# First stage with a ring of single PSUM banks, the causal mask as a matrix product, and a new order of events

### Which function is being tuned?

```python
    mod = (_silu(L0_c) @ L0_wmod).reshape(L0_c.shape[0], 6, 1, -1)
    ...
    h = _layernorm(x, axis=-1) * (1 + ca) + sa
    x = x + ga * _L0_attn_ref(h, ...)
    h = _layernorm(x, axis=-1) * (1 + cb) + sb
    x = x + gb * _L0_ffn_ref(h, L0_ffn_weight, L0_ffn_scale_weight, L0_ffn_bias)
    ...
    # inside _L0_attn_ref
        q = _rmsnorm(q, q_norm_scale)
        k = _rmsnorm(k, k_norm_scale)
        q = _apply_rope(q, cos, sin) * head_scale
        k = _apply_rope(k, cos, sin)
        logits = jnp.einsum('btgrh,bsgh->bgrts', qg, k, preferred_element_type=jnp.float32) * head_scale
        causal = pos[:, None] >= pos[None, :]
        logits = jnp.where(causal[None, None, None, :, :], logits, jnp.finfo(jnp.float32).min)
        probs = jax.nn.softmax(logits, axis=-1).astype(jnp.float16)
        out = jnp.einsum('bgrts,bsgh->btgrh', probs, v)
        return out @ wo.astype(jnp.float16) + bo.astype(jnp.float16)
```

### What does the change do?

It acts on the front stage alone. The ring has eight single banks in place of four pairs; the events of scores with few columns (the "s" events of the first two query tiles, the "st" events of the last two key tiles) hold both heads in one bank, as do kt, qt, q2, pv and at, and all others hold two. In "st" the mask is added to the diagonal block by a product of `later_key` with the identity, as "s" did already, and GpSimd's triangle is gone. One "pv" event covers all four heads of a group, so its reciprocal and product on VectorE are half as many and twice as large. `probs` has three places by pairs of heads in place of two, without the unused columns. Five of the six subtractions that make the low parts of `h_parts` go from VectorE to GpSimd. The scaling of the maximum is a tensor_tensor with a constant tile in place of a tensor_scalar. The order of events is another, in all its tables.

```diff
+PROB_RING = 3
+POOL_LOWS = (("A low", 0), ("A low", 1), ("A low", 2), ("B low", 0), ("B low", 1))
...
-INTERLEAVE = "ONNNOONONONNONNNOOOOO"
+LATE_AT = 1
+INTERLEAVE = "ONNNOONONNNOOONNNOOO"
+BANKS = 8
+def width(ev):
+    kind = ev[0]
+    if kind in ("s", "st"):
+        return 2 if (ev[2] if kind == "s" else TB - 1 - ev[3]) >= 2 else 1
+    return 2 if kind in ("gb", "xt", "pj", "out", "ta", "ff", "tb", "kq") else 1
+def ring_places(ring):
+    at_bank, counts, holder = 0, [0] * BANKS, [None] * BANKS
+    first, turn, before = {}, {}, {}
+    for ev in ring:
+        if ev == ("kq",) or at_bank + width(ev) > BANKS:
+            at_bank = 0
+        own = range(at_bank, at_bank + width(ev))
+        counts[at_bank] += 1
+        first[ev], turn[ev] = at_bank, counts[at_bank]
+        before[ev] = sorted({holder[i] for i in own} - {None}, key=ring.index)
+        for i in own:
+            holder[i] = ev
+        at_bank = (at_bank + width(ev)) % BANKS
+    return first, turn, before
...
-        own = ([("q2", g)] + [("st", g, 0, j) for j in range(2)] + late + [("st", g, 0, 2), ("st", g, 0, 3)]
-               + [("st", g, 1, j) for j in range(TB)] + [("pv", g, 0)])
-        late = [("pv", g, 1)]
+        own = [("q2", g)] + [("st", g, pr, j) for pr in range(2) for j in range(TB)]
+        own[LATE_AT:LATE_AT] = late
+        late = [("pv", g)]
...
-        probs = n.sb("probs", [P, 2, TB, 2, S], F16)
+        probs = n.sb("probs", [P, PROB_RING, first_col[TB]], F16)
...
         def banks(ev):
-            s = place[ev] % SLOTS
-            return ps[:, 2 * s:2 * s + 2, :]
+            return ps[:, first_bank[ev]:first_bank[ev] + width(ev), :]
+        def halves(ev):
+            return banks(ev) if width(ev) == 2 else banks(ev).rearrange("p a (h n) -> p (a h) n", h=2)
...
-                    m, out = place[ev], banks(ev)
-                    if m >= SLOTS:
-                        emptied(pe, ring[m - SLOTS])
+                    out = halves(ev) if kind in ("s", "st") else banks(ev)
+                    for before in held_before[ev]:
+                        emptied(pe, before)
...
                         for h in range(2):
-                            last = nc.tensor.matmul(out[:, h, 0:S - j * P], kt[:, gg % G0, 2 * pr + h, j * P:(j + 1) * P],
-                                                    qt2[:, gg % G0, j * P:S], start=True, stop=True)
+                            nc.tensor.matmul(out[:, h, 0:S - j * P], kt[:, gg % G0, 2 * pr + h, j * P:(j + 1) * P],
+                                             qt2[:, gg % G0, j * P:S], start=True, stop=False)
+                            last = nc.tensor.matmul(out[:, h, 0:P], t["later_key"][:, :], t["identb"][:, :], start=False,
+                                                    stop=True)
...
-                        pe.wait_ge(masked, 2 * gg + pr + 1)
...
+                        for pr in range(2):
+                            pe.wait_ge(exp_done, number[("st", gg, pr, TB - 1)])
...
-                        if j == 0 and gg:
-                            filled(act, ("pv", gg - 1, pr))
+                        before = 2 * gg + pr - PROB_RING
+                        if j == 0 and before >= 0:
+                            filled(act, ("pv", before // 2))
...
-                            nc.vector.tensor_scalar(qa[:, b % 2, :, R0 * g:R0 * (g + 1), D0], top[:, :, R0 * g:R0 * (g + 1)],
-                                                    -1.0 / SHIFT, None, ALU.mult).then_inc(shift_set, 1)
+                            nc.vector.tensor_tensor(qa[:, b % 2, :, R0 * g:R0 * (g + 1), D0], top[:, :, R0 * g:R0 * (g + 1)],
+                                                    by_shift[:, :, :], ALU.mult).then_inc(shift_set, 1)
...
-                        nc.vector.reciprocal(rden[:, pr, :, :], o[:, :, :, D0]).then_inc(rden_done, 1)
+                        nc.vector.reciprocal(rden[:, :, :], o[:, :, :, D0]).then_inc(rden_done, 1)
...
-                    elif kind in ("A low", "B low"):
+                    elif kind in ("A low", "B low") and ev not in POOL_LOWS:
...
-                    elif kind == "st" and ev[3] == TB - 1:
-                        _, gg, pr, _ = ev
-                        pool.wait_ge(exp_done, number[ev])
-                        tri = probs[:, pr, :, :, 0:P]
-                        nc.gpsimd.affine_select(out=tri, in_=tri, compare_op=ALU.is_ge, fill=0.0, base=0,
-                                                pattern=[[0, TB], [0, 2], [1, P]], channel_multiplier=-1).then_inc(masked, 1)
+                    elif ev in POOL_LOWS:
+                        b = ev[1]
+                        high, low = (a_high, a_low) if kind == "A low" else (b_high, b_low)
+                        cols = slice(b * S, (b + 1) * S)
+                        pool.wait_ge(high, b + 1)
+                        nc.gpsimd.tensor_tensor(hp[:, 1, :, cols], ht[:, :, :], hp[:, 0, :, cols].bitcast(F32),
+                                                ALU.subtract).then_inc(low, 1)
```

More of the change, by code:

```diff
@@ L86 @@
 RING0 = ("mod", "gb", "xt", "pj", "kt", "qt", "s", "q2", "st", "pv", "at", "out", "ta", "ff", "tb", "kq")
[L89 to L94, removed]
@@ L95 @@
-FIRST_AT = {"dec10": (0, 0), "diag0": (0, 8), "dec11": (0, 11), "dec12": (0, 14), "dec13": (0, 16), "dec14": (1, 7),
-            "dec15": (1, 8), "gb0": (2, 3), "diag1": (2, 11), "w ffn": (2, 12), "gb1": (2, 14), "diag2": (2, 14),
-            "gb2": (3, 1), "diag3": (3, 1), "gb3": (3, 13)}
-INTERLEAVE = "ONNNOONONONNONNNOOOOO"
+PROLOGUE_AT = {"L stats": (0, 0), "L rstd": (0, 0), "L norm": (0, 10), "xt": (0, 13), "pj0": (0, 17), "pj1": (0, 17),
+               "sq": (1, 1), "ss": (1, 9), "std": (1, 12), "krot": (1, 13), "rms": (1, 14), "qn": (1, 18),
+               "rot": (2, 0), "va": (2, 8), "rope": (2, 11), "kt": (2, 12), "qt0": (2, 17)}
@@ new lines @@
+POST_AT = {"A add": (0, 0), "at": (0, 7), "A rstd": (0, 11), "out": (0, 12), "A stats": (0, 18), "A norm": (1, 8),
+           "ta": (1, 14), "A low": (1, 16), "bias": (1, 17), "B add": (2, 4), "ff": (2, 11), "B stats": (2, 14),
+           "B rstd": (2, 16), "B low": (3, 3), "B norm": (3, 7), "tb": (3, 14)}
+FIRST_AT = {"dec12": (0, 0), "diag0": (0, 0), "dec10": (0, 4), "dec11": (0, 6), "dec13": (1, 8), "dec14": (1, 19),
+            "diag1": (2, 0), "diag2": (2, 4), "gb0": (2, 8), "gb1": (2, 16), "w ffn": (3, 1), "diag3": (3, 2),
+            "gb2": (3, 5), "dec15": (3, 9), "gb3": (3, 20)}
@@ new lines @@
+OPENING = ("L_stats.0 dec.0 mod.0 L_rstd.0 cast dec.1 L_norm.0 dec.2 dec.3 xt.0 dec.4 pj.0.0 "
+           "mod_copy.0 pj.0.1 mod.1 std.0 kt.0 dec.5 sq.0 rms.0 va.0 dec.6 mod.2 krot.0 rp.0 qt.0.0 "
+           "dec.7 rp.1 s mod_copy.1 mod_copy.2 rp.2 dec.8 s s s dec.9 s s s s s mod.3 mod_copy.3")
+LATE_AT = 1
[6 more added lines that the diff above has]
+    return 2 if kind in ("gb", "xt", "pj", "out", "ta", "ff", "tb", "kq") else 1
@@ L126, in scores @@
         return out
[L128 to L135, removed]
+    order, opened = [], scores(0)
+    for name in OPENING.split():
+        if name == "s":
+            order.append(opened.pop(0))
+        elif "." in name:
+            kind, numbers = name.split(".", 1)
+            order.append((kind.replace("_", " "),) + tuple(int(v) for v in numbers.split(".")))
+        else:
+            order.append((name,))
+    order += opened
     late = []
@@ L154, in front_order @@
     order.insert(order.index(("q2", GROUPS - 1)) + 1, ("w0",))
-    last = [("pv", GROUPS - 1, 0), ("tb", B - 2), ("B low", B - 2)]
-    return [ev for ev in order if ev not in last] + [("kq",), last[1], last[0]] + late + [last[2]]
+    last = [("st", GROUPS - 1, 1, TB - 1), ("tb", B - 2), ("B low", B - 2)]
+    return [ev for ev in order if ev not in last] + [("kq",), last[0], last[1]] + late + [last[2]]
 class EarlyNorm:
@@ L389, in front_stage @@
     ring = [ev for ev in order if ev[0] in RING0]
-    place = {ev: n for n, ev in enumerate(ring)}
     assert len(set(order)) == len(order)
+    first_bank, turn, held_before = ring_places(ring)
     number, seen = {}, {}
@@ L395, in front_stage @@
         number[ev] = seen[ev[0]]
-    assert place[("kq",)] % 4 == 0 and place[("kq",)] >= len(ring) - 4
+    assert first_bank[("kq",)] == 0
+    assert all(first_bank[ev] > 1 for ev in ring[ring.index(("kq",)) + 1:])
     x, hp = t["x"], t["h_parts"]
-    NH, hd, SLOTS = H0 + G0, D0 // 2, 4
+    NH, hd = H0 + G0, D0 // 2
     def rows(b):
@@ L439, in front_stage @@
         qt, qt2 = n.sb("qt", [P, G0, S], F16), n.sb("qt2", [P, G0, S], F16)
-        probs = n.sb("probs", [P, 2, TB, 2, S], F16)
-        top, rden = n.sb("top", [P, TB, H0], F32), n.sb("rden", [P, 2, TB, 2], F32)
+        first_col = [2 * sum(S - i * P for i in range(j)) for j in range(TB + 1)]
+        probs = n.sb("probs", [P, PROB_RING, first_col[TB]], F16)
+        top, rden = n.sb("top", [P, TB, H0], F32), n.sb("rden", [P, TB, R0], F32)
+        by_shift = n.sb("by_shift", [P, TB, R0], F32)
```

(61 more changed lines are left out.)

### What does the profiler show before the change?

One profiled execution on the slowest core, in us unless ns is written; L12 is line 12 of the kernel. 1 busy time (PEld: TensorE's weight loads), 2 busy tenths in 40 slices (PEclk: granted clock), 3 DMA queues, 4 the chain that ended last, 5 costly groups with the idle time before them and its releaser, 6 DMA issues. The chain is left out here.

```text
span 1168.4 us, 21636 instructions
## 1 busy us (share of the span) xinstructions
PE 1062.5 (91%) x7268; PEld 909.7 (78%) x7268; DVE 919.3 (79%) x1860; ACT 734.3 (63%) x1390; POOL 334.3 (29%) x346
## 2 busy tenths in 40 slices
PE   5979787778999999999999999999999998869994
PEld 4645555556888899899899989989988986659993
DVE  6787889857778778778778778778778787987775
ACT  5577686766666666666666666666666654635650
POOL 3375545443311111101101111110111134753440
PEclk9699798988999999999999999999999998989997
DMA  7110000109704004004004004004001000454436
GB/s 280 68 46 14 12 9 15 41 2 103 120 1 128 10 10 118 9 9 118 9 9 118 9 9 118 9 9 118 9 9 38 1 1 22 134 183 117 122 93 224
DMA packets 62325, 72.16 MB, mean 62 GB/s; under 512 B 21841, under 2 KB 49617, under 8 KB 61234
## 3 DMA queue, kind: packets, MB, share of 16 engines
q1 hardware_dynamic: 58850, 61.90, 20.8%
q0 software_dynamic: 3408, 9.39, 2.1%
HBM read 36.39 MB, written 32.78 MB: 59 GB/s over the span
## 5 line engine op out<-in xcount | busy, mean ns | idle before, releaser
L1475 PE MATMUL all_psum<-all_h_parts,attn_wp 128*128 128x512 f32 x1140 | 297.5, 396 | 0.0
L1647 ACT CAST attn_pp<-attn_p 128x512 fp32r<-128x512 f32 (+3 forms) x256 | 117.4, 459 | 198.0 <-DVE attn_p L1746 196.0
L1475 PEld LDWEIGHTS all_psum<-all_h_parts,attn_wp 128*128 128x128 f32 x1140 | 209.8, 189 | 39.7
L1885 POOL TENSOR_TENSOR all_gate<-all_gate,attn_sq 128x512 f32<-128x512 f32 x64 | 84.8, 1325 | 503.9 <-ACT attn_sq L1658 503.8
L1727 DVE TENSOR_TENSOR attn_pp<-attn_p,attn_pp 128x512 fp32r<-128x512 f32 (+3 forms) x256 | 198.1, 774 | 6.5 <-ACT attn_pp L1647 6.5
L1554 PE MATMUL all_psum<-attn_qkp 128*128 128x512 f32 (+3 forms) x768 | 164.8, 323 | 3.7 <-DVE attn_qkp L1727 3.7
L1501 PE MATMUL all_psum<-attn_pp,attn_vp 128*128 128x512 f32 (+3 forms) x768 | 163.8, 322 | 1.0 <-DVE attn_pp L1727 0.5
L1501 PEld LDWEIGHTS all_psum<-attn_pp,attn_vp 128*128 128x128 f32 x768 | 129.4, 189 | 21.6 <-issue 1.2
L1554 PEld LDWEIGHTS all_psum<-attn_qkp 128*128 128x128 f32 x768 | 124.8, 190 | 12.5 <-issue 4.3
L1746 DVE TENSOR_TENSOR attn_p<-all_psum,attn_mask 128x512 f32<-128x512 f32 (+3 forms) x256 | 123.7, 483 | 2.0 <-PE all_psum L1554 0.8
L1003 DVE TENSOR_REDUCE front_top<-all_psum 128x2 f32<-128x256 f32 (+3 forms) x128 | 100.7, 816 | 25.5 <-PE all_psum L650 25.4
(11 more groups left out here) (374 smaller groups left out, 1825.0 us busy)
## 6 DMA issues: line engine op xcount, KB each, us to landing
expert_rows<-attn_empty SPq DMA_DIRECT2D x8, 2080.0 KB, 11.3
all_wraw<-in_w1p SPq DMA_DIRECT2D x8, 1024.0 KB, 5.8
all_yacc<-expert_rows SPq DMA_DIRECT2D x39, 130.5 KB, 2.3
attn_mask<-decay_masks SPq DMA_DIRECT2D x16, 256.0 KB, 2.7
experts_wx<-expert_results SPq DMA_DIRECT2D x6, 512.0 KB, 7.9
experts_xraw<-in_wx SPq DMA_DIRECT2D x4, 608.0 KB, 4.2
all_wraw<-in_wx SPq DMA_DIRECT2D x4, 608.0 KB, 5.2
all_x<-in_x SPq DMA_DIRECT2D x4, 512.0 KB, 7.3
```

The source lines that it names most:

```text
L1475: last = nc.tensor.matmul(out, wp[:, a, k, col:col + P], hh[:, c, k, b * S:(b + 1) * S], start=(m == 0), stop=(m == 5))
L1647: nc.scalar.copy(pp[:, u % 2, 0, cols], p[:, cols]).then_inc(p_hi, 1)
L1885: nc.gpsimd.tensor_tensor(cols, cols, sq[:, h, :], ALU.add).then_inc(summed, 1)
```

### What were the times without the change?

| what | before |
|---|---|
| median of three executions, us | 1172.35 |
| span of the profiled execution, first to last instruction, us | 1168.4 |
| mean granted TensorE clock, share of full speed | 0.954 |
| last "pv" product of the front stage starts at, us | 257.56 |
| first TensorE product after the barrier starts at, us | 262.15 |
| busy over the whole span: TensorE, VectorE, ScalarE, GpSimd | 91%, 79%, 63%, 29% |
| GpSimd busy with the 32 triangles of `probs`, us | 36.8 |

### Faster or slower?

Faster: a run takes 1.7% less time than it did.

The changed kernel takes 1151.45 us (median of four executions, 1151.12 to 1151.61) against 1172.42 us for the kernel before, also the median of four: ratio 0.9825, 95% interval 0.9808 to 0.9843, so 20.97 us faster by the medians and 1.75% by the ratio. The profiled execution took 1151.6 us and has a span of 1149.6 us.

A forecast was written before the change was run, and what follows sets the result against it. VectorE led an unsaturated front stage; with some 20 us taken off it and 256 products added, TensorE was to become the limit. The 9 us put as gain included earlier hand-overs and a fuller clock: 1163 us, range 1149 to 1175.

The forecast's parts named there:

- That the gain arrives whole behind the barrier: Behind the first barrier, at about 258 us: unchanged work follows, so each microsecond saved before it should reach the end whole.
- VectorE leads, and the rest is handing over: Front stage's steady part: no engine saturated; VectorE busy 43.7 us of 50, TensorE 40.9, ScalarE 39.7.
- The sum of VectorE's savings: Front stage: low parts 7.6 us, reciprocals 3.1, products about as much, scaling 6.6; together some 20 us of about 200.
- The old form of the scaling: VectorE's scaling of the maximum: 612 ns against a reciprocal's 195; 6.6 us saved if the new form runs like the reciprocal.
- TensorE becomes the limit: Front stage: 256 added mask products limit what returns of VectorE's 20 us to 9 us, 0.5 us a step.
- the 26 to 38 us: TensorE, front stage: cost of 256 added mask products, 26 us by weight loads, 38 us by busy time in "s".
- the finer ring: PSUM ring in the front stage: lets TensorE run further ahead; no size given.
- VectorE's relief: Front stage: some 20 us of work removed from VectorE, of which only part was expected to come back.

### Why was the prediction too small?

The prediction was 1163 us, 9 us faster; the kernel took 1151.45 us, 21 us faster. The direction was right, but for the most part not for the reason given.

**That the gain arrives whole behind the barrier** held nearly: the stage ends 20.7 us earlier in the profile, and the span is 18.8 us shorter. What makes the 2 us between them stays open: in the eight profiles the part behind the barrier, the same program in all, took from 904.9 to 909.3 us. The granted clock in its first 20 us does not order them (0.68 with 908.2 us, 0.73 with 906.3, 0.75 with 909.3, 0.88 with 904.9).

**VectorE leads, and the rest is handing over**: VectorE was the fullest engine of the steps, as read, and the prediction then priced only the work. The sum of VectorE's savings was put at some 20 us; the trace shows 13.6 us. The low parts went from 9.1 to 1.2 us there, the reciprocals from 6.2 to 4.0, the products behind them from 9.3 to 6.8, and the scaling of the maxima only from 9.8 to 7.7 and not to 3.2. The old form of the scaling was not slow by itself, as the prediction took it: with the mask made on TensorE in the kernel before and no VectorE instruction changed, the same sixteen took 3.7 us.

**"TensorE becomes the limit, and only part of VectorE's 20 us can come back: I put 9 us, 0.5 us a step"** is the step that failed. The change saved 1.4 us a step. TensorE did not become the limit: the mask product in place of GpSimd's triangle, with nothing else changed, left the kernel before at 1170.78 us beside 1172.15, and making each mask product twice in the changed kernel moved the time from 1151.45 to 1153.13 us, within the noise of their ratios, and the end of the stage by 4.5 us in the profile, a third of what the added products take to issue. One reason is the price. At the lower level of the granted clock, 1.2 GHz (a granted share of 0.50, from 227 to 230 us), a mask product takes 0.11 us from its start to that of the next one, and at 2.4 GHz (1.00 from 230.6 to 231.2 us) some 0.055 us, as this stretch of the changed kernel shows (start, duration, instruction):

```profile
227.66 0.31 PE L704 MATMUL all_psum<-all_identb,all_later_key 128*128 128x128 bf16 x1
227.77 0.52 PE L702 MATMUL all_psum<-front_qt,front_kt 128*128 128x384 f16 x1
...
230.65 0.22 PE L704 MATMUL all_psum<-all_identb,all_later_key 128*128 128x128 bf16 x1
230.70 0.33 PE L702 MATMUL all_psum<-front_qt,front_kt 128*128 128x384 f16 x1
```

The granted clock rose from 0.87, 0.88 and 0.95 in the three 50 us stretches from 45 to 195 us to 0.96, 1.00 and 1.00, so 256 products cost an estimated 14 us of issue (256 times 0.055), not the 26 to 38 us that the prediction took from loads and busy times. But a fuller clock alone did not make the gain: with ring and order of before put back into the changed kernel, the stage ran at 0.94, near the 0.95 of the changed kernel, and the kernel took 1176.87 us.

**What the prediction left without a term is the main cause.** Of the finer ring (eight single PSUM banks in place of four pairs) it said, without a figure, that it lets TensorE run further ahead; of the new order of events it said nothing. The gain comes from these two, and near half of what they give (by the ratios 12 of 27 us) comes only from having both: with the old ring put back into the changed kernel it took 1169.51 us, with the old order 1173.89 us, with both 1176.87 us, and with neither put back 1151.45 us. What they do is shorten VectorE's waits for scores: 37.7 us in the stage with neither new part, 35.6 with the ring alone, 33.0 with the order alone, 14.8 us with both, while VectorE's work stays between 187.6 and 191.2 us in all four. In the Trainium skill, Perfetto Trace Analysis, section Optimization Strategy says that a gap that keeps coming back on the engine that should be full can mean too little PSUM for the next tile. The trace agrees as far as it goes: TensorE's loads for scores waited 27.5 us for a reader with slots of two banks and 12.9 us with single banks, in the new order. In the old order, single banks took this wait of TensorE's only from 26.6 to 21.3 us, and VectorE's from 37.7 to 35.6 us.

**VectorE's relief** did not pay by itself, against the prediction's sum: the other parts of the change, without ring and order, cut VectorE's work by 11 us and made the kernel 0.54% slower, since its idle time grew from 55.9 to 72.8 us. It is of use in the new order: with the low parts back on VectorE, and one of their events moved to suit, the changed kernel took 1164.53 us, mostly because VectorE then stood waiting for ScalarE's casts.

What stays open: the order was changed in several tables at once, and no run separates which of its moves lets TensorE use the single banks. One of its effects can be read: in the old order five of the sixteen scalings of the maxima took 1.9 to 2.1 us beside a low part on GpSimd, in the changed kernel none did. Nor did a run give the kernel before the ring and the order alone, so it is not shown what the two are worth without the rest of the change.

### What carries over to other kernels?

Where engines hand tiles to each other and none is full, count the idle time of the leading engine as well as its work: work taken from it came back as idle time until the buffers and the order let its inputs arrive earlier. A deeper buffer and a new order should be tried together, since each alone can look poor: here 18% and 37% of what both gave. Before an added product is called the new limit, double it in a run: here 256 more, an estimated 14 us of issue, moved the end of the stage by 4.5 us.

### What did the runs show of the hardware?

A small VectorE instruction can take six times its time beside a GpSimd instruction. In the changed kernel twelve of the sixteen scalings of the maxima (16 values in each partition) take 0.23 us. The four others take 1.12 to 1.35 us, and each ends within 0.1 us of the end of a GpSimd instruction that had started before it. One of them (start, duration, engine; 129.46 + 1.35 = 130.81 and 128.37 + 2.35 = 130.72):

```profile
128.37 2.35 POOL L1135 TENSOR_TENSOR all_x<-all_x,front_upd 128x1024 f32<-128x1024 f32 x1 [2.36 <-DVE front_upd L1087]
...
129.46 1.35 DVE L1060 TENSOR_TENSOR front_qa<-front_top,front_by_shift 128x16 f16<-128x16 f32 x1
```

So writing the scaling as a tensor_tensor did not free it. In the Trainium skill, SBUF — State Buffer, section Who interferes with whom says that a VectorE instruction with two inputs in SBUF contends with a GpSimd instruction that reads SBUF, and that the order of issue decides which of them blocks the other; these two rows agree, as the addition on GpSimd started first. VectorE's instructions also grew shorter when the mask of the kernel before went from GpSimd's 32 triangles to products on TensorE: the low parts fell from 1516 to 1218 ns each, the scaling in its old form from 612 to 230 ns, and VectorE's work in the stage by 10.3 us, with none of its instructions changed.
